# Expert passes in pairs, the transposes of both in one run, and another order of weight loads

## The edit

The loop over groups of three passes becomes a loop over pairs of passes. TensorE does the eight transposes of both passes in one run (with the token transposes of later groups between them while there are any), then both first halves of the next pair, then both second halves. The transposes of an odd pass go into the banks of `Yp`, of the last one into `Hp[0]`; those of the tokens go into `Hp[1]`. Waits follow the buffers. SyncE issues the same loads in another order: for instance the first weights of experts 10 and 11 ahead of the second weights of 6 to 9.

```diff
--- before.py
+++ after.py
@@ -594,6 +594,11 @@
         Tp = G[0:2]
         Yp = [G[2], Op]
 
+        def turned_in(m):
+
+            return Tp if m % 2 == 0 else [Hp[0][:, half, :] for half in range(2)] if m == PASSES - 1 else Yp
+
+
 
         l_tokw0, l_tokw1, l_turn, l_cols, l_tab, l_mask, l_live, l_bias, l_table, l_gain, l_attn0, l_attn1, l_ffn0, l_zero = (
             sem("l_tokw0"), sem("l_tokw1"), sem("l_turn"), sem("l_cols"), sem("l_tab"), sem("l_mask"), sem("l_live"), sem("l_bias"), sem("l_table"), sem("l_gain"), sem("l_attn0"), sem("l_attn1"), sem("l_ffn0"), sem("l_zero"))
@@ -783,14 +788,26 @@
             first(5)
             second(5)
             sp.dma_start(b2_late, i["in_b2"][:, EXP * MAIN // 128 * DIM:]).then_inc(b2_here[1], 16)
-            for g in range(EXP // 4 - 1):
-                coming = range(4 * g + 6, min(4 * g + 10, EXP))
-                sp.wait_ge(hid_full[1], 3 * g + 3)
-                for e in coming:
-                    first(e)
-                sp.wait_ge(y_full, 3 * g + 3)
-                for e in coming:
-                    second(e)
+            sp.wait_ge(hid_full[1], 3)
+            for e in range(6, 10):
+                first(e)
+            sp.wait_ge(hid_full[1], 6)
+            for e in range(10, 12):
+                first(e)
+            sp.wait_ge(y_full, 3)
+            for e in range(6, 10):
+                second(e)
+            for e in range(12, 14):
+                first(e)
+            sp.wait_ge(y_full, 6)
+            for e in range(10, 14):
+                second(e)
+            sp.wait_ge(hid_full[1], 9)
+            for e in range(14, 16):
+                first(e)
+            sp.wait_ge(y_full, 9)
+            for e in range(14, 16):
+                second(e)
 
 
         @block.gpsimd
@@ -1065,6 +1082,9 @@
                     pe.wait_ge(late_taken, m // 3 + 1)
                 else:
                     pe.wait_ge(pair_taken, m + 1 if m < 2 else m // 3 + 2)
+                if m in (3, 5, 7):
+                    pe.wait_ge(pair_taken, m // 2 + 2)
+                    pe.wait_ge(late_taken, m // 2 + 1)
                 for e in experts:
                     pe.wait_ge(w1_here[e % W1_SLOTS], 32 * (e // W1_SLOTS + 1))
                 for half in range(2):
@@ -1078,27 +1098,26 @@
 
             def turn_hidden(m):
 
+                if m == 1:
+                    pe.wait_ge(pair_taken, 2)
+                    pe.wait_ge(late_taken, 1)
+                elif m % 2 and m < PASSES - 1:
+                    pe.wait_ge(y_summed, m - 1)
                 for half in range(2):
                     pe.wait_ge(hid_staged[half], m + 1)
-                    if m:
-                        pe.wait_ge(hid_ready[half], m)
+                    if m % 2 == 0 and m:
+                        pe.wait_ge(hid_ready[half], m - 1)
                     for c in range(HC // 2):
-                        ins = tr(Tp[half][:, c * 128:(c + 1) * 128], staged[m % 2][:, (half * HC // 2 + c) * 128:(half * HC // 2 + c + 1) * 128], ident)
+                        ins = tr(turned_in(m)[half][:, c * 128:(c + 1) * 128], staged[m % 2][:, (half * HC // 2 + c) * 128:(half * HC // 2 + c + 1) * 128], ident)
                     ins.then_inc(hid_turned[half], 1)
 
             def second_half(m):
 
-                g, part = divmod(m, 3)
                 experts, width, at = members(m)
-                if g < EXP // 4 - 1:
-                    if part == 0:
-                        pe.wait_ge(late_taken, g + 2)
-                    elif part == 1:
-                        pe.wait_ge(pair_taken, g + 3)
-                if part == 2:
+                if m >= PASSES - 2:
                     pe.wait_ge(y_summed, m - 1)
-                elif g == EXP // 4 - 1:
-                    pe.wait_ge(y_summed, 3 * g)
+                else:
+                    pe.wait_ge(hid_ready[m % 2], m // 2 * 2 + 2)
                 for e in experts:
                     pe.wait_ge(w2_here[e % W2_SLOTS], 32 * (e // W2_SLOTS + 1))
                 for half in range(2):
@@ -1118,26 +1137,22 @@
             first_half(0)
             turn(Yp[1], pair_tile(1)).then_inc(pair_turned, 1)
             turn(Yp[0], late_tile(0)).then_inc(late_turned, 1)
-            for g in range(EXP // 4):
-                if g:
-                    first_half(3 * g)
-                first_half(3 * g + 1)
-                turn_hidden(3 * g)
-                if g < EXP // 4 - 1:
-                    if g:
-                        pe.wait_ge(y_summed, 3 * g)
-                    else:
-                        pe.wait_ge(pair_taken, 2)
-                        pe.wait_ge(late_taken, 1)
-                    turn(Yp[3 * g % 2], late_tile(g + 1)).then_inc(late_turned, 1)
-                    turn(Yp[(3 * g + 1) % 2][:, 0:256], pair_tile(2 * g + 2))
-                    turn(Yp[(3 * g + 1) % 2][:, 256:512], pair_tile(2 * g + 3)).then_inc(pair_turned, 1)
-                first_half(3 * g + 2)
-                turn_hidden(3 * g + 1)
-                second_half(3 * g)
-                turn_hidden(3 * g + 2)
-                second_half(3 * g + 1)
-                second_half(3 * g + 2)
+            first_half(1)
+            for m in range(0, PASSES, 2):
+                turn_hidden(m)
+                if m < PASSES // 2:
+                    g = m // 2
+                    pe.wait_ge(hid_staged[0], m + 2)
+                    turn(Hp[1][:, 0, 0:256], pair_tile(2 * g + 2))
+                    turn(Hp[1][:, 0, 256:512], pair_tile(2 * g + 3)).then_inc(pair_turned, 1)
+                    pe.wait_ge(hid_staged[1], m + 2)
+                    turn(Hp[1][:, 1, 0:256], late_tile(g + 1)).then_inc(late_turned, 1)
+                turn_hidden(m + 1)
+                if m < PASSES - 2:
+                    first_half(m + 2)
+                    first_half(m + 3)
+                second_half(m)
+                second_half(m + 1)
 
 
         @block.scalar
@@ -1268,7 +1283,7 @@
                     act.wait_ge(y_full, m - 1)
                 for c in range(HC // 2):
                     for a, e in enumerate(experts):
-                        ins = eng.activation(hT[:, m % 2, c, a * width:(a + 1) * width], Tp[0][:, c * 128 + a * width:c * 128 + (a + 1) * width], ACT.Relu,
+                        ins = eng.activation(hT[:, m % 2, c, a * width:(a + 1) * width], turned_in(m)[0][:, c * 128 + a * width:c * 128 + (a + 1) * width], ACT.Relu,
                                              bias=b1T[:, e * HC + c:e * HC + c + 1])
                 ins.then_inc(hid_ready[0], 1)
 
@@ -1277,17 +1292,16 @@
             stage(0)
             act.wait_ge(pair_turned, 2)
             take_pair(Yp[1], 1, 1)
-            for g in range(EXP // 4):
-                if g:
-                    stage(3 * g)
-                stage(3 * g + 1)
-                hidden(3 * g)
-                if g < EXP // 4 - 1:
-                    act.wait_ge(pair_turned, g + 3)
-                    take_pair(Yp[(3 * g + 1) % 2], 2 * g + 2, 2)
-                stage(3 * g + 2)
-                hidden(3 * g + 1)
-                hidden(3 * g + 2)
+            stage(1)
+            for m in range(0, PASSES, 2):
+                hidden(m)
+                if m < PASSES // 2:
+                    act.wait_ge(pair_turned, m // 2 + 3)
+                    take_pair(Hp[1][:, 0, :], m + 2, 2)
+                hidden(m + 1)
+                if m < PASSES - 2:
+                    stage(m + 2)
+                    stage(m + 3)
 
 
         @block.vector
@@ -1478,7 +1492,7 @@
                     dve.wait_ge(y_full, m - 1)
                 to = hT[:, m % 2, HC // 2:, :].rearrange("p c (e n) -> p c e n", e=n)
                 bias = b1T[:, experts[0] * HC:(experts[0] + n) * HC].rearrange("p (e c) -> p c e", e=n)[:, HC // 2:, :]
-                link(eng.tensor_tensor(to, Tp[1].rearrange("p (c e n) -> p c e n", c=HC // 2, e=n), bc(bias, 3, width), ALU.add))
+                link(eng.tensor_tensor(to, turned_in(m)[1].rearrange("p (c e n) -> p c e n", c=HC // 2, e=n), bc(bias, 3, width), ALU.add))
                 eng.tensor_scalar(hT[:, m % 2, HC // 2:, :], hT[:, m % 2, HC // 2:, :], 0.0, None, ALU.max).then_inc(hid_ready[1], 1)
 
             def residual(m):
@@ -1499,21 +1513,19 @@
 
             stage(0)
             take_late(Yp[0], 0)
-            for g in range(EXP // 4):
-                if g:
-                    stage(3 * g)
-                stage(3 * g + 1)
-                hidden(3 * g)
-                if g < EXP // 4 - 1:
-                    take_late(Yp[3 * g % 2], g + 1)
-                stage(3 * g + 2)
-                hidden(3 * g + 1)
-                for part in range(3):
-                    residual(3 * g + part)
-                result(3 * g)
-                hidden(3 * g + 2)
-                result(3 * g + 1)
-                result(3 * g + 2)
+            stage(1)
+            for m in range(0, PASSES, 2):
+                hidden(m)
+                if m < PASSES // 2:
```

(9 more changed lines are left out.)

## The program it belongs to

```python
score = softmax(xf @ Wg + bg)                     # 16 experts
gate, idx = max(score), argmax(score)
pos = rank of the token among those of its expert # cap = 76 tokens each
keep = pos < cap
buf[idx, pos] += xf where keep                    # [16, 76, 256]
h = relu(einsum('ecd,edh->ech', buf, W1) + b1)    # W1 [16, 256, 1024]
y = einsum('ech,ehd->ecd', h, W2) + b2            # W2 [16, 1024, 256]
out = where(keep, y[idx, pos] * gate, 0)
```

## The kernel as it stood

| | |
|---|---|
| median of 3 runs | 338.93 us (338.5 to 341.75) |
| the profiled execution | 340.15 us, span 338.2 us |
| TensorE busy | 318.2 us, 94% of the span |
| VectorE, ScalarE, GpSimd busy | 195.9, 171.4, 132.1 us |
| granted TensorE clock, mean | 0.984 |
| DMA | 61.05 MB, mean 181 GB/s |
| chain that ended last | TensorE 76%, VectorE 10%, issue 4%, GpSimd 4%, DMA 3% |
| largest lines of the chain | second halves (L1108) 13%, first halves (L1075) 13% |
| hidden transposes (L1086) | 4% of the chain |

### One profiled run, no edit

The page is one execution under the profiler, slowest core; times in us unless marked ns, Lnnn a source line. Parts: engine busy times, 40 slices in busy tenths (PEclk is TensorE's granted clock), DMA queues, the critical chain, the costliest instruction groups (busy, mean ns, idle before and its releaser), DMA issues.

```text
span 338.2 us, 8858 instructions
## 1 busy us (share of the span) xinstructions
PE 318.2 (94%) x3244; PEld 230.8 (68%) x3244; DVE 195.9 (58%) x532; ACT 171.4 (51%) x485; POOL 132.1 (39%) x245
## 2 busy tenths in 40 slices
PE   4997999999999999999999999788999999999993
PEld 3785778788897888888888788584464464464461
DVE  4356999748358967765956999821252351351350
ACT  0949945575546676666665576611450450450440
POOL 2147787724325874556644553640003012012012
PEclk9899999999999999999999999969999999999999
DMA  6999900000000051430013417939999998974300
GB/s 226 409 391 415 428 35 20 23 21 23 17 25 13 21 164 53 166 117 24 18 40 83 176 52 261 378 108 363 385 391 389 349 397 323 347 288 151 108 10 13
DMA packets 38234, 61.05 MB, mean 181 GB/s; under 512 B 10591, under 2 KB 29000, under 8 KB 37840
## 3 DMA queue, kind: packets, MB, share of 16 engines
q1 hardware_dynamic: 33912, 51.14, 43.0%
q10 hardware_dynamic: 2632, 7.10, 5.5%
q0 software_dynamic: 1648, 2.24, 2.0%
HBM read 54.21 MB, written 8.48 MB: 185 GB/s over the span
## 4 chain that ended last, share of the span: by engine, by line
PE 76%; DVE 10%; issue 4%; POOL 4%; DMA 3%; ACT 1%; DVEq 0%; POOLq 0%
PE bank L1108 13%; PE bank L1075 13%; PE bank L961 9%; PE bank L1014 5%; PE bank L991 5%; PE bank L1001 4%; PE bank L972 4%; PE bank L1086 4%; PE bank L1030 3%; PE bank L1037 3%; PE bank L946 3%; PE bank L937 2%; PE bank L1020 2%; DVE st L1308 2%; PE bank L895 2%
## 5 line engine op out<-in xcount | busy, mean ns | idle before, releaser
L862 POOL DMA_INDIRECT out<-mid,idx x12 | 11.7, 976 | 97.6 <-DVE mid L1497 97.6
L843 POOL TENSOR_TENSOR mid<-mid,tab 128x608 f32<-128x608 f32 x32 | 38.3, 1203 | 28.1 <-PE bank L991 21.1
L1108 PE MATMUL bank<-early,mid 128*64 128x256 f32 (+1 forms) x448 | 43.7, 381 | 0.0
L1271 ACT ACTIVATE mid<-bank,cols 128x64 f32<-128x64 f32 (+1 forms) x128 | 25.8, 331 | 25.1 <-PE bank L1086 25.1
L1075 PE MATMUL bank<-early,mid 128*64 128x512 f32 (+1 forms) x192 | 36.2, 596 | 0.7 <-ACT mid L1254 0.7
L1108 PEld LDWEIGHTS bank<-early,mid 128*64 128x64 f32 (+1 forms) x448 | 25.3, 123 | 15.8 <-issue 2.9
L1401 DVE TENSOR_REDUCE mx<-bank 102x16 f32<-102x608 f32 x32 | 25.2, 787 | 18.3 <-PE bank L991 18.1
L961 PE MATMUL bank<-xnT,attn 128*128 128x256 f32 (+1 forms) x160 | 34.8, 371 | 0.7 <-DVE attn L1349 0.7
L961 PEld LDWEIGHTS bank<-xnT,attn 128*128 128x128 f32 x160 | 29.0, 190 | 4.3 <-issue 1.3
L828 POOL TENSOR_TENSOR rs<-rs,mhalf 128x1 f32<-128x1 f32 (+2 forms) x50 | 29.5, 591 | 4.2
L937 PE MATMUL bank<-early 128*128 128x256 f32 (+2 forms) x120 | 28.1, 395 | 0.0
(11 more groups left out here) (161 smaller groups left out, 630.0 us busy)
## 6 DMA issues: line engine op xcount, KB each, us to landing
early<-in_w SPq DMA_DIRECT2D x52, 512.0 KB, 7.8
expert_in<-k_empty SPq DMA_DIRECT2D x6, 514.0 KB, 26.2
early<-in_xf SPq DMA_DIRECT2D x4, 768.0 KB, 16.8
early<-in_xt ACTq DMA_DIRECT2D x4, 768.0 KB, 22.6
xnT<-in_w SPq DMA_DIRECT2D x4, 512.0 KB, 7.9
tokens<-in_w SPq DMA_DIRECT2D x4, 512.0 KB, 8.6
attn<-in_w SPq DMA_DIRECT2D x4, 512.0 KB, 8.6
mid<-expert_in SPq DMA_DIRECT2D x6, 257.0 KB, 6.1
```

The lines of the kernel that those rows point to most:

```text
L843: eng.tensor_tensor(km[:, n % 2], bc(kT[:, :, n * PCOLS:(n + 1) * PCOLS], 2, 4), bc(bc(quarterm[:, :], 2, PCOLS), 1, KC), ALU.mult).then_i ...
L1108: ins = mm(Yp[m % 2][a * width:(a + 1) * width, 0:DIM], hT[:, m % 2, c, a * width:(a + 1) * width], w2s[e % W2_SLOTS][:, c, :], start=c == ...
L1271: ins = eng.activation(hT[:, m % 2, c, a * width:(a + 1) * width], Tp[0][:, c * 128 + a * width:c * 128 + (a + 1) * width], ACT.Relu, bias ...
```

## Timing with the edit

Slower: a run takes 3.4% more time than it did.

The changed kernel takes 350.83 us (median, 349.41 to 353.99) against 339.5 us of the kernel before (median of four runs): the ratio is 1.034, with a 95% interval of 1.029 to 1.038. It is slower by about 11 us.

The account below looks back on a forecast made before the run. TensorE was taken to bound the expert stage. 338.9 - 0.7 (joints) + 1.2 (pass 3) + 2.0 (last second weights) + 0.3 (pass 10) = 341.7 us, with a range of 338.8 to 343.8 us.

Parts of the forecast that it names:

- TensorE is the bound: Expert stage: TensorE works in one unbroken row from first hidden transposes to last second half; only shortening it wins time.
- The saving: Expert stage: twelve runs of transposes become six, plus a little at joints between first halves; about 0.7 us won.
- the 0.09 us that was forecast: Transposes: time saved at each of six joints, from 1.02 us before products to 0.93 us before other transposes.
- The wait at pass 3: Pass 3 (experts 4 and 5) starts at 245.9, expert 5's first weight comes at about 247.2: 1.2 us of waiting.
- The term for pass 10: First weights of experts 14 and 15, behind 4 MB of second weights, land about when pass 10 wants them: 0.3 us.
- The term for the last pair: Second weights of experts 14 and 15: 7.5 us to issue and land, against 3.6 plus 1.95 us: 2.0 us waiting.
- The prediction's own way to a slower kernel: Late passes: queue 2 us later for pass 10 and the last wait whole, giving 343.7 us.

## Review

### Why the prediction was wrong

**The main cause of the 11 us.** TensorE stood waiting for weights twice, 4.07 us for the first weights of experts 14 and 15 (which pass 10, the first pass of the last pair, needs) and 3.75 us for their second weights. After each wait it ran for some microseconds at a granted clock of 0.50 to 0.54, which cost another 1.7 and 2.8 us. The new order puts the first halves of a pair ahead of the second halves of the pair before, and that shortens the time between the moment at which a load can leave and the moment at which it is needed. Ahead of pass 10, 6 MB of weights stand in the queue, the wanted 2 MB last. In the kernel before, the 6 MB began to leave at 282.93 us and pass 10 started at some 311.5 us (half of the row of 7.02 us from 307.98 us), which is 28.6 us of room. In the changed kernel it is 17.8 us (289.67 to 307.46). For the second weights of experts 14 and 15 the room was 17.2 us (308.04 to 325.24) and is 5.4 us. With the loads of these weights issued earlier, the second ones into slots that were already free, and passes and work as in the changed kernel, it took 339.5 us, 1.003 (1.000 to 1.006) of the kernel before; that settles it.

The account over the expert stage, from its first to its last product: 100.96 us before and 112.55 us after. The wait at pass 10 is 4.1, that before the last pair's second halves 3.7, that at pass 3 0.8; the low clock is 1.7 (8.88 against 7.16 us for the same first halves in the run with earlier loads) and 2.8 (10.10 against 7.31 us); the pairing saves 1.5 us. The sum is 11.6.

**What was right.** The prediction said that TensorE is the bound, and that the change can only gain at the joints between its pieces and lose where the row is broken. It also named the places of all three waits for weights: pass 3, pass 10, and the second weights of experts 14 and 15. The saving, forecast at 0.7 us, came out twice as large: in the run with earlier loads the stage took 101.68 us, 2.21 us of them waits (1.59 at pass 3, 0.62 for ScalarE ahead of the last pair's second halves, which was not forecast), so the rest is 99.47 us, 1.5 below 100.96. About 0.9 us of that is in the transposes, as forecast in kind: six joints gave some 0.15 us each (for instance 1.90 us for two runs of eight, where two single ones took 1.02 each) and not the 0.09 us that was forecast. As much is in the second halves (for instance 7.04 us for two, where it was 7.20); first halves lost 0.4. The wait at pass 3, forecast at 1.2 us, was 0.8 in the profiled execution of the changed kernel and 1.6 to 1.9 in five others. These small waits eat the saving, which is why the pairing is worth nothing measurable even with no late load left: the changed kernel without the loads of experts 6 to 15 took 340.32 us, 1.001 (0.997 to 1.004) of the kernel before.

**The term for pass 10 was mis-sized: 0.3 us forecast, 4.07 measured.** The prediction let the first weights of experts 14 and 15, behind 4 MB of second weights, land about when pass 10 wants them, and gave no working for it. The room was 17.8 us; the 6 MB took 21.6 us, 289.67 to 311.25. The trace of the kernel before could have told that the room is too small: 6 MB that began to leave at 282.93 us kept its DMA engines busy until about 303.2 us, 20.3 us. And the end of busy engines is not the landing: in the changed kernel the DMA share over the 16 engines was 0.85 from 307.5 to 309.5 us and 0.09 (37 GB/s) from 309.5 to 311.5, while TensorE still waited. By these numbers about one per cent of the 6 MB was still under way in the last 2 us. The Trainium skill, "DMA: Bandwidth & Descriptors", section "Why a DMA increments its semaphore by 16 and not by 1", says that the engines of one DMA finish independently, and that only the full count means landed data. The trace agrees in that TensorE still waited while the mean share was down to 0.09; which engine was last, no view here shows.

**The term for the last pair was mis-sized: 2.0 us forecast, 3.75 measured.** From issue to landing of the last second weights the prediction put 7.5 us, from the issue's 2.0 us and a median landing of 5.5 us. It was 8.9 us (323.92 to 332.86), plus 0.25 us until TensorE started; the room between was 5.4 us, about as forecast. A median of four landings is not the last one's, and the last one's was 7.1 us from its start.

**The step that was missing: what a wait does to the clock.** The sum took every product behind a wait at its full speed. The granted clock was 0.50 to 0.54 behind both waits, and 0.50 behind one of 10.85 us that the old order of loads brought at pass 7 (the two experts' first half then took 6.1 us for some 3.5). It stayed at 1.00 behind the waits of 0.8 and 1.6 us at pass 3. With the two long waits filled by idle products (of constants, their result unused), loads as late as ever, the clock stayed at 1.00 and the time was 346.78 us against 350.83. So some 4 of the 11 us are the clock's. The Trainium skill, "TensorE: Matmul & The Clock Gate", section "Part 1: The HAM clock gate", says that TensorE's clock is gated to half when it idles and released again when it works; these rows agree, with 0.50 and 1.00 as the two levels.

The prediction's own way to a slower kernel, the loads 2 us later for pass 10, pointed at the right place. It ended at 343.7 us because it had little more than half of either long wait and nothing of the clock.

**Theories that fell.** I first held that the queue had built up a backlog in earlier passes. Without 2 MB of earlier loads (the second weights of experts 6 and 7) the queue was nearly empty ahead of the critical issues (DMA share 0.11, where it was 1.05 in the changed kernel), and the wait was still 3.96 us, the time 351.89 us. Nor is it bandwidth as a whole: with the loads of experts 14 and 15 issued earlier all 20 MB arrived in time for the late passes. Nor is it the new order of loads: the new passes with the old order took 365.45 us, with a wait of 10.85 us at pass 7. The new order is a repair of what the new passes do to the slots, and an incomplete one.

### What to carry to other kernels

When work is reordered on an engine that is always busy, write down for every load the moment at which its slot comes free, the moment at which its data is needed, and the measured time of all that is queued from the first to it, counted to the last landing and not to a median or to the end of the busy share; a transfer of 21.6 us for a room of 17.8 was the largest single part of this result. Price each wait of TensorE of some 4 us with the low clock behind it, here another 1.7 to 2.8 us in the changed kernel, and look for buffers that are already free before accepting a late issue. A saving at the joints, here 1.5 us of 101, has to be set against waits of the same size elsewhere, such as the 2.2 us at pass 3 and for ScalarE.

### What was not expected of the hardware

When the clock goes down, and for how long. In the changed kernel it was still 1.00 through the wait of 4.07 us (307.5 to 311.5 us) and 0.52 in the 3.5 us of products that followed. In the wait of 3.75 us it fell before the end (0.68 on average from 331.3 to 333.1 us), and then stayed low for nearly 6 us of products. So two waits of nearly the same length cost 1.7 and 2.8 us in the same execution. Nor does the place decide it: behind waits of 4.07 and 3.96 us at pass 10 the same first halves took 8.88 us in the changed kernel and 9.81 us in the one without the second weights of experts 6 and 7. And the tail of a queue: for 2 us TensorE was held up while the DMA engines were busy for only 0.09 of the time.
